# Sign-weight FFN on TensorE: high and low parts interleaved word by word, sign matrix stored reversed

**Profiler page.** How to read it: one execution, slowest core, us unless ns; L and a number is a source line. 1 busy time by engine, 2 the same in 40 slices (tenths; PEclk the granted TensorE clock), 3 DMA queues, 4 the chain that set the end, 5 groups by cost and what they waited for, 6 DMA issues and landing times.

```text
span 1212.3 us, 20908 instructions
## 1 busy us (share of the span) xinstructions
PE 1194.9 (99%) x6368; PEld 1025.6 (85%) x6369; DVE 997.3 (82%) x1311; ACT 902.2 (74%) x1802; POOL 186.6 (15%) x136
## 2 busy tenths in 40 slices
PE   6999999999999999999999999999999999999998
PEld 5888888888888888888888888888888888888887
DVE  7888888888888888888888888887888888888886
ACT  6677777777777777777777777777777777777773
POOL 0111111111111111111111111111111111111111
PEclk9999999999999999999999999999999999999999
DMA  7223322332332332233233223323323322332331
GB/s 278 70 105 112 130 104 104 132 110 104 120 122 104 108 134 104 104 127 115 104 117 125 104 104 134 108 104 123 119 104 113 129 104 104 132 110 104 121 122 69
DMA packets 41723, 140.65 MB, mean 116 GB/s; under 512 B 6385, under 2 KB 7410, under 8 KB 41714
## 3 DMA queue, kind: packets, MB, share of 16 engines
q1 hardware_dynamic: 39632, 140.53, 32.4%
q10 hardware_dynamic: 2082, 0.01, 0.1%
HBM read 73.41 MB, written 67.11 MB: 116 GB/s over the span
## 4 chain that ended last, share of the span: by engine, by line
PE 95%; DVE 2%; ACT 1%; issue 1%; DMA 1%; POOL 0%; SPq 0%; DVEq 0%; ACTq 0%
PE big_ps L308 76%; PE h_ps L278 18%; DMA w_rows<-in_L_ffn_weight 1%; DVE signT L433 0%; DVE h L387 0%; PE var_ps L288 0%; ACT hw L230 0%; DVE lo L403 0%; DVE sq_turn L409 0%; ACT hi L222 0%; DVE xs L395 0%; ACT w_sign L243 0%; DVE scaled L498 0%; DVE ys L376 0%; PE big_ps L330 0%
## 5 line engine op out<-in xcount | busy, mean ns | idle before, releaser
L308 PE MATMUL big_ps<-signT,hi 128*128 128x512 f32 x2064 | 651.8, 396 | 2.1 <-DVE signT L433 2.1
L308 PE MATMUL big_ps<-signT,lo 128*128 128x512 f32 x2064 | 638.9, 390 | 0.0
L308 PEld LDWEIGHTS big_ps<-signT,lo 128*128 128x128 f32 x2064 | 387.7, 188 | 84.1
L308 PEld LDWEIGHTS big_ps<-signT,hi 128*128 128x128 f32 x2064 | 378.3, 188 | 74.5 <-DVE signT L433 2.3
L230 ACT ACTIVATE hw<-h,lnw_t 128x128 f32<-128x128 f32 x1024 | 314.2, 390 | 135.6 <-DVE h L387 135.6
L572 POOL TENSOR_TENSOR rstd<-var_eps,neg_half 128x1 f32<-128x1 f32 x128 | 185.5, 1449 | 983.4 <-DVE var_own L425 976.6
L403 DVE TENSOR_TENSOR lo<-hw,hi 128x1024 fp32r<-128x1024 f32 x129 | 158.0, 1225 | 151.3 <-ACT hi L222 151.3
L278 PEld LDWEIGHTS h_ps<-subj_w,xc 128*128 128x128 f32 x2048 | 249.3, 192 | 9.9
L278 PE MATMUL h_ps<-subj_w,xc 128*128 x2048 | 249.9, 275 | 0.0
L207 ACT ACTIVATE x_copy<-xs 128x1024 f32<-128x1024 f32 x128 | 135.3, 1057 | 140.4 <-DMA xs<-in_x 140.4
L387 DVE TENSOR_TENSOR h<-h_ps,bias_dev 128x1024 f32<-128x1024 f32 x128 | 156.5, 1222 | 30.0 <-PE h_ps L278 30.0
(11 more groups left out here) (33 smaller groups left out, 136.3 us busy)
## 6 DMA issues: line engine op xcount, KB each, us to landing
xs<-in_x SPq DMA_DIRECT2D x128, 512.0 KB, 3.7
out<-ys SPq DMA_DIRECT2D x127, 512.0 KB, 2.9
w_rows<-in_L_ffn_weight SPq DMA_DIRECT2D x8, 512.0 KB, 8.0
subj_w<-in_L_cond_weights SPq DMA_DIRECT2D x1, 512.0 KB, 12.7
bias_dev<-in_fside_8xS SPq DMA_DIRECT2D x1, 512.0 KB, 13.5
out_gain<-in_L_ffn_gamma SPq DMA_DIRECT2D x1, 512.0 KB, 8.8
out_shift<-in_L_ffn_beta SPq DMA_DIRECT2D x1, 512.0 KB, 9.6
out<-ys SPq DMA_DIRECT2D x2, 256.0 KB, 2.0
```

Of the source, the lines that this page charges most:

```text
L308: return nc.tensor.matmul(big_ps[:, par, o:o + HALF], part[:, par, k * P:(k + 1) * P], signT[:, k, o:o + HALF], start=(k == 0 and part is hi),
```

**Old kernel.**

| what | value |
|---|---|
| median of the runs | 1215.55 us |
| profiled execution: its own time / its span | 1214.16 / 1212.3 us |
| granted TensorE clock, mean | 0.999 |
| PE matmul busy | 1194.9 us (99%), 6368 instructions |
| PE weight load busy | 1025.6 us (85%), 6369 instructions |
| VectorE busy | 997.3 us (82%) |
| ScalarE busy | 902.2 us (74%) |
| GpSimd busy | 186.6 us (15%) |
| chain that ended last, by engine | PE 95%, VectorE 2%, ScalarE 1% |
| chain that ended last, by line | L308 large product 76%, L278 projection 18% |

**Reference program.**

```python
# x: (128, 128, 1024); weights: (8, 128, 128); weight: (1024, 1024)
h   = einsum('bct,bcd->bdt', x, weights[subjects]) + bias[subjects][:, :, None]
mean, var = mean(h, -1), mean((h - mean)**2, -1)
xn  = (h - mean) * rsqrt(var + 1e-5) * ln_weight + ln_bias
out = x + einsum('bsk,ok->bso', xn, sign(weight)) * max(abs(weight)) * gamma + beta
```

**Modification.**

`hi` and `lo` of one buffer become the even and odd words of one tile `pair_0` or `pair_1` of [128, 1024, 2]; a tile of 68 words stands between the two. Each half (512 columns) of `signT` is stored in reversed column order and read by the large product with a step of minus one.

```diff
-        hi = sb("hi", [P, 2, T], f32r)
-        lo = sb("lo", [P, 2, T], f32r)
+        pair_0 = sb("pair_0", [P, T, 2], f32r)
+        gap = sb("gap", [P, 68])
+        pair_1 = sb("pair_1", [P, T, 2], f32r)
+        hi = [pair_0[:, :, 0], pair_1[:, :, 0]]
+        lo = [pair_0[:, :, 1], pair_1[:, :, 1]]
...
-                nc.scalar.activation(hi[:, par, :], hw[:, par, :], ACT.Copy).then_inc(hi_done, 1)
+                nc.scalar.activation(hi[par], hw[:, par, :], ACT.Copy).then_inc(hi_done, 1)
...
-                return nc.tensor.matmul(big_ps[:, par, o:o + HALF], part[:, par, k * P:(k + 1) * P],
-                                        signT[:, k, o:o + HALF], start=(k == 0 and part is hi),
+                return nc.tensor.matmul(big_ps[:, par, o:o + HALF], part[par][:, k * P:(k + 1) * P],
+                                        signT[:, k, o:o + HALF][:, ::-1], start=(k == 0 and part is hi),
                                         stop=(k == K - 1 and part is lo))
...
-                nc.vector.tensor_tensor(lo[:, par, :], hw[:, par, :], hi[:, par, :].bitcast(f32),
+                nc.vector.tensor_tensor(lo[par], hw[:, par, :], hi[par].bitcast(f32),
                                         ALU.subtract).then_inc(lo_done, 1)
...
-                nc.vector.tensor_copy(signT[:, :, j * P:(j + 1) * P], turn_ps[j % 4])\
+                end = (j // 4 + 1) * HALF - (j % 4) * P
+                nc.vector.tensor_copy(signT[:, :, end - P:end][:, :, ::-1], turn_ps[j % 4])\
                   .then_inc(kept, 1)
```

**Estimate beforehand.** The prediction took TensorE to bound the kernel, with VectorE and ScalarE binding after a gain of at most 43 us. It took 27 us off 1215.5 for the large product's steps, giving 1188 us, range 1170 to 1255.

**Effect.** Slower: a run takes 2.2% more time than it did.

The kernel after takes 1241.85 us (1241.41 and 1242.29) against 1215.55 us: a ratio of 1.0216, 95% interval 1.0172 to 1.026. It is slower by 26 us; 1188 us was forecast. That it is slower is clear; whether by more than 2% is not, as the interval holds 1.02.

The account below looks back on a forecast made before the run.

Parts of the forecast that it names:

- TensorE bounds the kernel, in the large product: In the chain's 9.19 us window, the large product's 32 steps take 7.38 us, the projection 1.78 us.
- The failed step: Large product's steps: the extra 8 ns come from two reads disturbing each other; most of it goes, 27 us gained.
- The extra of 8 ns: Large product: a step takes 231 ns against the projection's 222; 0.26 us a window, 33 us over 128 windows.
- The weight loads don't bind: TensorE: the projection swaps weights every 111 ns, so a load with twice the reading time still fits under a step.
- VectorE's loop caps any gain at 0.34 us a window, 43 us in all: Loop of hi, lo, sum of squares, scaled and h: its only idle time before h is 0.34 us, waiting for TensorE.
- The rival, hi and lo slowed by half to 1318 us: Words two apart slow hi and lo by 1.14 us, 0.34 free: about 1318 us; slower by over 2%: chance 0.26.

**Why the prediction was wrong.**

The forecast was 1188 us, 27 us faster; measured were 1241.85 us against 1215.55, ratio 1.0216 (1.0172 to 1.026), 26 us slower. The measured time lies within the range that was given, 1170 to 1255 us, but on the other side of the time before; the range's upper end came from no sum.

The main cause is the reading of the sign matrix with a step of minus one. A step of the large product, 512 columns, is then paced at 233.3 ns instead of 227.9 ns (the mean distance in the trace from the start of one step to the start of the next, without the first of each window). With the reversal alone the kernel took 1236.22 us against 1215.22, 21 us more; 5.4 ns x 30 distances x 128 windows are 20.7 of them. The pace stayed at 233.3 to 233.4 ns when each weight load read one word over and over, and when it was cut to a quarter of its columns (108 instead of 188 ns). So within these runs it belongs to the reversed moving operand and not to what the loads do. What the reversal costs depends on the forward pace that it replaces: with loads that stood still the forward pace was 230.7 ns and the reversal cost 9.3 us (1235.47 against 1226.16), with quarter loads 231.4 ns and 8.7 us (1226.53 against 1217.79).

The pairs and the 68 words between them add little on top, 234.2 against 233.3 ns and 5.6 us, though without the reversal they take the pace to 232.4 ns and the kernel to 1233.68 us against 1215.22. Both parts cost the same thing, the 227 ns at which the kernel before settles after some nine steps of each window. That pace was in part a matter of where the tiles lie: with nothing but 272 bytes put between `hi` and `lo`, it was 231.9 ns and the kernel took 1228.33 us against 1215.05. How much of the pairs' cost is the step of two words and how much the place was not separated.

Point by point:

- **TensorE bounds the kernel, in the large product: right.** All that changed on the chain is its piece of 7.38 us, now 7.56 or 7.66.
- **The failed step: that the extra ns of a step come from the two reads disturbing each other, and that the change takes most of them away.** The prediction called this an estimate that no row showed. There was room: with the pairs in place and the moving operand standing still a step took 215.8 ns, 12 ns less than before. But the change took none of it away; the steps became 6 ns longer. And easing the other read gave nothing: with loads that stood still the forward steps took 230.7 ns, with loads of a quarter 231.4. The room came back only when the moving operand no longer walked through SBUF, and the change kept that walk and turned it round. As no run had steps without any load, it isn't excluded that even a short or still load takes a part. Nor was there a reason in the rows for the change to go towards less rather than more.
- **The extra of 8 ns was itself a little off.** It set 231 ns, 7.38 us over 32, against the projection's 222 ns. The first distance in each window is 315 ns; without it the mean is 227.9 ns. A mean over a piece of the chain hid one long and thirty short steps. Against 222 ns, 227.9 leaves 6 ns for each of the thirty, 23 us over the kernel and not 33.
- **The weight loads don't bind: right for all steps but the first of a window.** With the pairs they grew from 188 to 196 ns, and with the moving operand still the steps ran at 215.8 ns beside them. At the first step of each window a load is exposed: a quarter of it shortened the first distance from 315 to 232 ns, 83 ns or 11 us over 128 windows, which the prediction put at nothing.
- **VectorE's loop caps any gain at 0.34 us a window, 43 us in all: right in kind, too large in size.** With the moving operand still and the pairs in place the window was 8.94 us instead of 9.19, the chain lay 41% on VectorE and 34% on ScalarE, and the kernel took 1185.46 us, 30 us less than before. The profile before had told of 30: `h` waited for TensorE 30.0 us in sum, since it waits in three windows of four only. The waits from 600 to 1150 us, 60 windows (us in total, times, longest us):

```profile
DVE h L387 <- PE h_ps L278: 14.7, 45, 0.3
```

  One window's idle time was taken for all. The forecast gain of 27 us would thus have needed nearly all that there was.
- **The rival, hi and lo slowed by half to 1318 us: did not happen.** `hi` grew by 0.11 us, less than the 0.34 us to spare, `lo` by nothing. The slower side came by a way that was not among those named. The rival's 1318 us also lay outside the prediction's own range.

The Trainium skill, "TensorE: Matmul & The Clock Gate", in "Step-by-step: what each phase is for", gives back-to-back matmuls of 512 columns as 512 cycles plus about 2.5 ns, some 216 ns. The run with the moving operand standing still agrees, 215.8 ns; no kernel here with a walking one reached it.

The Trainium skill, "Advanced Engine Details and Errata", in "SBUF Cachelines", has 16-byte lines and full performance as long as an access pattern hits a line at least twice. By that, neither words two apart nor a step of minus one should cost. `lo` agrees (1225 to 1229 ns). ScalarE's write of `hi` doesn't (1061 to 1169 ns), nor does TensorE's moving operand: backwards it took 233.3 ns a step, forwards in the same place 227.9, and the measurement decides.

What stays open is the mechanism: why the forward reading is paced anywhere from 224 to 237 ns and settles at 227 for one placement of the weights, and why the reversed reading holds 233.3. That 272 bytes between `hi` and `lo` matter hints that weights and moving operand interact forwards, but the tiles declared after `lo` may have moved as well, and the other engines work on them at the same time. The addresses that TensorE reads are not the whole of it either: they repeat every two windows, and yet in the kernel after three windows of four had a pace of 233.3 to 233.4 ns and the fourth 236.7; the kernel's loop is written out for four windows. The runs with still and short loads say that it isn't simply more load, more delay.

**What to carry to other kernels.**

When TensorE is nearly always busy, take the distance between the starts of its matmuls rather than the mean of a piece: it shows whether the steps stand at their floor, whether they settle, and whether one long step hides among them. A tuned kernel may owe a per cent to where its tiles lie (13 of 1215 us here), so any edit that moves a tile should be timed against one that moves the tile alone. Leave the moving operand forward and contiguous unless a run shows otherwise, and ask of any "disturbance" that is to be removed which run would show that it is there.

**What the runs showed of the hardware.**

- 272 bytes put between the two tiles of weights made the kernel 13 us slower (1228.33 against 1215.05 us, one run each), with no other edit; the tiles declared after them may have moved too.
- With contiguous weights, a moving operand read with a step of minus one ran at 233.3 to 233.4 ns for 512 columns in all windows and under three kinds of weight load; with weights at every second word it was 234.2 ns in the mean, with steps of 231 to 238 ns. Forwards the steps mostly ranged from 224 to 237 ns.
- With the moving operand reading one column over and over, the same steps took 215.8 ns, beside weight loads of 196 ns.
- A weight load that reads one word 128 times takes as long as one that reads 128 words (189 against 188 ns), and made the forward kernel slower, 1226.16 against 1215.27 us.
- ScalarE writing every second word took 1169 ns for 1024 columns instead of 1061; VectorE reading one source and writing at every second word took 1229 instead of 1225.
- The first distance in a window fell from 315 to 232 ns with a quarter of the weight load, while the later steps got no shorter (231.4 against 227.9 ns): the load is exposed at the first step.
